# Causal term of the row maximum as four 64-row products in place of two full-array products

**Profile.** How to read it: one execution, slowest core, us unless ns; L and a number is a source line. 1 busy time by engine, 2 the same in 40 slices (tenths; PEclk the granted TensorE clock), 3 DMA queues, 4 the chain that set the end, 5 groups by cost and what they waited for, 6 DMA issues and landing times.

```text
span 156.7 us, 2991 instructions; the slowest of 8 cores (154.8 to 156.7 us)
## 1 busy us (share of the span) xinstructions
PE 137.2 (88%) x1176; PEld 93.9 (60%) x1176; DVE 103.7 (66%) x177; ACT 75.6 (48%) x99; POOL 48.3 (31%) x70
## 2 busy tenths in 40 slices
PE   3028978999999999999999999998999999996990
PEld 0014756676656556567655566666776777884770
DVE  1606895886698769657885969857646155387813
ACT  7504834231112664238963565594798954404130
POOL 5601073100033352005000914539415620035220
PEclk9999999999999999999999999999999999999997
DMA  4898268470000877045003000000000000001111
GB/s 81 225 370 180 81 239 228 164 244 2 0 0 14 304 183 252 0 79 201 0 6 75 2 0 4 0 0 8 4 0 4 0 0 4 0 2 67 67 67 67
DMA packets 9581, 12.64 MB, mean 81 GB/s; under 512 B 856, under 2 KB 7136, under 8 KB 9440
## 3 DMA queue, kind: packets, MB, share of 16 engines
q1 hardware_dynamic: 9568, 12.46, 26.2%
HBM read 4.98 MB, written 1.05 MB: 39 GB/s over the span
## 4 chain that ended last, share of the span: by engine, by line
PE 69%; DVE 11%; ACT 6%; DMA 5%; issue 4%; POOL 2%; SPq 1%; POOLq 0%; DVEq 0%
PE ring L535 13%; PE pv_bank L510 11%; PE ring L456 10%; PE ring L431 9%; PE ring L490 8%; PE ring L465 7%; DMA mod_sb<-mod_w 5%; DVE post_area L822 4%; ACT PT L631 4%; PE ring L559 4%; DVE norm_area L709 3%; PE ring L519 2%; PE pv_bank L379 2%; DVE rmax L769 1%; PE ring L420 1%
## 5 line engine op out<-in xcount | busy, mean ns | idle before, releaser
L631 ACT ACTIVATE PT<-ring 128x1024 f32<-128x1024 f32 x40 | 39.6, 1028 | 16.6 <-PE ring L490 16.4
L769 DVE TENSOR_REDUCE rmax<-ring 128x2 f32<-128x768 f32 (+1 forms) x32 | 33.7, 1086 | 8.2 <-PE ring L465 8.0
L913 POOL TENSOR_SCALAR_AFFINE_SELECT PT<-PT 128x512 f32<-128x512 f32 (+1 forms) x24 | 19.0, 802 | 29.4 <-ACT PT L631 29.2
L456 PE MATMUL ring<-Ks,Qs 64*128 64x256 f32 (+3 forms) x128 | 22.1, 383 | 0.6 <-ACT PT L631 0.4
L510 PE MATMUL pv_bank<-PT,Va 128*32 128x256 f32 (+1 forms) x384 | 20.0, 347 | 0.0
L490 PE MATMUL ring<-Qs,Ks 64*128 64x256 f32 (+1 forms) x192 | 18.5, 305 | 0.3 <-DVE rmax L769 0.3
L431 PE MATMUL ring<-hT,qk_sb 128*128 128x256 f32 x64 | 16.9, 414 | 1.8 <-ACT hT L597 1.8
L761 DVE TENSOR_REDUCE rmax<-ring 128x6 f32<-128x768 f32 x16 | 14.8, 953 | 4.1 <-PE ring L465 4.1
L490 PEld LDWEIGHTS ring<-Qs,Ks 64*128 64x128 f32 x192 | 13.1, 185 | 5.7 <-issue 2.9
L456 PEld LDWEIGHTS ring<-Ks,Qs 64*128 64x128 f32 x128 | 10.8, 184 | 8.3 <-issue 4.5
L431 PEld LDWEIGHTS ring<-hT,qk_sb 128*128 128x128 f32 x64 | 12.8, 208 | 4.7 <-ACT hT L597 2.8
(11 more groups left out here) (80 smaller groups left out, 180.3 us busy)
## 6 DMA issues: line engine op xcount, KB each, us to landing
Ks<-post_area SPq DMA_DIRECT2D x12, 256.0 KB, 2.7
Qs<-post_area SPq DMA_DIRECT2D x12, 256.0 KB, 2.9
xin<-x SPq DMA_DIRECT2D x4, 256.0 KB, 8.5
gated_w<-mod_w SPq DMA_DIRECT2D x1, 1024.0 KB, 11.4
late_sb<-late_w SPq DMA_DIRECT2D x4, 256.0 KB, 7.7
out<-post_area SPq DMA_DIRECT2D x4, 256.0 KB, 2.0
mod_sb<-mod_w SPq DMA_DIRECT2D x1, 512.0 KB, 8.2
gate_sb<-gate_rows SPq DMA_DIRECT2D x2, 256.0 KB, 5.1
```

The lines of the kernel that those rows point to most:

```text
L456: mm(ring[:, banks[par], at:at + w], Qs[b][rows, n, q * P:(q + 1) * P], Ks[b][rows, n, 0:w], start=(at == 0), stop=False, skip_group_check ...
L631: fn(PT[:, k % PT_PAIRS, :, :], pair(("score", s, o, v)), ACT.Exp, scale=SCALE).then_inc(taken["act"], 1)
L769: v.tensor_reduce(out=rmax[:, s, qh, n:H:PAIRS], in_=banks[:, :, 0:(qh + 3) * P], axis=AX.X, op=ALU.max)\
L913: g_.affine_select(out=part, in_=part, compare_op=ALU.is_ge, fill=0.0, base=0, pattern=[[0, 2], [0, heads], [1, P]], channel_multiplier=-1 ...
```

**Old kernel.**

- time, median of 3 runs: 158.6 us (157.79 to 159.08)
- profiled execution: 158.47 us, span of its slowest core 156.7 us
- busy share of the span: PE 88%, PE weight loads 60%, DVE 66%, ACT 48%, POOL 31%
- chain that ended last: PE 69%, DVE 11%, ACT 6%, DMA 5%, issue 4%
- of it, `max` products (L456) and causal products (L465): 10% and 7%
- causal products, first and last start: 29.6 and 102.1 us
- busy from 48 to 64 us: PE 15.83 us, DVE 12.06 us, ACT 8.44 us
- busy from 64 to 80 us: PE 15.63 us, DVE 11.83 us, ACT 10.08 us
- busy from 80 to 96 us: PE 15.61 us, DVE 12.78 us, ACT 7.66 us
- reductions of the maximum: 48 on DVE, 48.5 us busy

**Task.**

```python
h = layernorm(x) * (1 + ca) + sa                  # x: [512, 256]
q, k, v = split(h @ in_proj.T)                    # 16 heads of width 16
scores = q @ k.T / sqrt(16)
scores = where(causal, scores, -inf)
attn = softmax(scores, axis=-1) @ v
x = x + ga * (attn @ out_proj.T)
h = layernorm(x) * (1 + cb) + sb
x = x + gb * channel_mix(h)                       # sigmoid(r) * (relu(k)^2 @ W_v)
```

**Modification.** The causal term of a head is now made in that head's own 64 rows. A full-array product had the 128x128 identity as weights and the mask as moving data. Now a diagonal block of 128 queries by 128 keys is added in two halves of 64 keys each: one product of 64 rows, with weights `mask_q` (64x128) and moving data `mask_k` (64x64), for each head and half. For the two-block steps the moving data are 2x64 columns. GpSimd makes the new constants with twelve selections over 64 partitions each, at its step `mod 0`, in place of two selections over 128 partitions at the start.

```diff
         th_sb = sb("th_sb", [P, EC, B])
         sT = sb("sT", [P, EC, QUARTER])
         ident = sb("ident", [P, P])
-        ident_b = sb("ident_b", [P, P], bf16)
-        mask_b = sb("mask_b", [P, P], bf16)
+        mask_q = sb("mask_q", [P, 2, P], bf16)
+        mask_k = sb("mask_k", [P, 2, HP], bf16)
         gr = sb("gr", [P, 4, P])
         kpat = sb("kpat", [P, 1])
 
...
                     for n in range(2 * b, s + 1):
                         for which in range(2):
                             pe.wait_ge(stack_loaded[n][which], STACK)
-                    pe.wait_ge(mask_ready, 1)
+                    pe.wait_ge(mask_step, 12)
                 free_bank(("max", s, u))
                 banks = PLAN[("max", s, u)][0]
                 n, qb = (u, 0) if j == 0 else (u // 2, 2 + u % 2)
...
                         rows = slice(ROWS * par, ROWS * (par + 1))
                         mm(ring[:, banks[par], at:at + w], Qs[b][rows, n, q * P:(q + 1) * P], Ks[b][rows, n, 0:w],
                            start=(at == 0), stop=False, skip_group_check=True)
-                for par in range(2):
-                    if j == 0:
-
-                        diagonal = ring[:, banks[par], :].rearrange("p (a k) -> p a k", a=2)[:, :, 0:P]
-                        masks = mask_b[:, :].unsqueeze(1).to_broadcast([P, 2, P])
-                    else:
-                        diagonal, masks = ring[:, banks[par], qb * P:(qb + 1) * P], mask_b[:, :]
-                    last = mm(diagonal, ident_b[:, :], masks, start=False, stop=True, skip_group_check=True)
+                for half in range(2):
+                    for par in range(2):
+                        rows = slice(ROWS * par, ROWS * (par + 1))
+                        if j == 0:
+                            blocks = ring[:, banks[par], :].rearrange("p (a k) -> p a k", a=2)
+                            diagonal = blocks[:, :, half * HP:(half + 1) * HP]
+                            masks = mask_k[rows, half, :].unsqueeze(1).to_broadcast([ROWS, 2, HP])
+                        else:
+                            diagonal = ring[:, banks[par], qb * P + half * HP:qb * P + (half + 1) * HP]
+                            masks = mask_k[rows, half, :]
+                        last = mm(diagonal, mask_q[rows, half, :], masks, start=False, stop=True, skip_group_check=True)
                 last.then_inc(filled, 1)
 
             def max_t(s):
...
                                  pattern=[[0, 1]], channel_multiplier=1).then_inc(zeros_ready if n < 3 else kpat_ready, 1)
             g_.memset(powers[:, :], -0.5)
             g_.memset(ident[:, :], 0.0)
-            g_.memset(ident_b[:, :], 0.0)
-            g_.memset(mask_b[:, :], 0.0).then_inc(zeros_ready, 1)
+            g_.memset(mask_q[:, :, :], 0.0)
+            g_.memset(mask_k[:, :, :], 0.0).then_inc(zeros_ready, 1)
             pool.wait_ge(zeros_ready, 5)
             g_.affine_select(out=ident[:, :], in_=ident[:, :], compare_op=ALU.not_equal, fill=1.0, base=0,
                              pattern=[[-1, P]], channel_multiplier=1).then_inc(ident_ready, 1)
-            g_.affine_select(out=ident_b[:, :], in_=ident_b[:, :], compare_op=ALU.not_equal, fill=1.0, base=0,
-                             pattern=[[-1, P]], channel_multiplier=1)
-            g_.affine_select(out=mask_b[:, :], in_=mask_b[:, :], compare_op=ALU.is_ge, fill=NEG, base=0,
-                             pattern=[[-1, P]], channel_multiplier=1).then_inc(mask_ready, 1)
+
+            def masks():
+
+                for a in range(2):
+                    rows, upper, lower = slice(HP * a, HP * (a + 1)), mask_k[HP * a:HP * (a + 1), :, :], mask_k[HP * a:HP * (a + 1), 1, :]
+                    g_.affine_select(out=upper, in_=upper, compare_op=ALU.is_ge, fill=NEG, base=0,
+                                     pattern=[[0, 2], [-1, HP]], channel_multiplier=1).then_inc(mask_step, 1)
+                    for half in range(2):
+                        part = mask_q[rows, half, :]
+                        g_.affine_select(out=part, in_=part, compare_op=ALU.not_equal, fill=1.0, base=-HP * half,
+                                         pattern=[[1, P]], channel_multiplier=-1).then_inc(mask_step, 1)
+                    pool.wait_ge(mask_step, 6 * a + 3)
+                    g_.affine_select(out=lower, in_=lower, compare_op=ALU.is_ge, fill=NEG, base=HP - 2,
+                                     pattern=[[0, HP]], channel_multiplier=-1).then_inc(mask_step, 1)
+                    for k in range(2):
+                        part = mask_q[rows, 1, HP * (1 - k):HP * (2 - k)]
+                        g_.affine_select(out=part, in_=part, compare_op=ALU.is_ge, fill=float(k), base=HP - 2,
+                                         pattern=[[0, HP]], channel_multiplier=-1).then_inc(mask_step, 1)
+                pool.wait_ge(mask_step, 12)
 
             def fill(which, b):
                 if which == 0 and b == 1:
...
 
             def mod(part):
                 if part == 0:
-
+                    masks()
                     for b in range(B):
                         last = g_.memset(Va[b][:, :, :, D:CT], 1.0)
                     last.then_inc(v_ones_ready, 1)
```

More of the change, by code:

```diff
@@ L24 @@
 QUARTER = P // 4
+HP = P // 2
 SCALE = 1.0 / D ** 0.5
@@ L209, in adaln_attention_channel_mix_kernel @@
         LATE = 16 * 4
-        zeros_ready, ident_ready, mask_ready = sem("zeros_ready"), sem("ident_ready"), sem("mask_ready")
+        zeros_ready, ident_ready, mask_step = sem("zeros_ready"), sem("ident_ready"), sem("mask_step")
         kpat_ready, k_filled, q_filled, v_ones_ready = (sem("kpat_ready"), sem("k_filled"),
```

**Effect.** Change in run time: -3.4%.

| | before | after |
|---|---|---|
| median | 158.6 us (157.79 to 159.08, 3 runs) | 152.89 us (152.37 to 154.02, 4 runs) |
| profiled execution | 158.47 us, span 156.7 us | 154.02 us, span 152.3 us |
| PE busy, instructions | 137.2 us, 1176 | 129.8 us, 1272 |
| DVE busy, share of the chain that ended last | 103.7 us, 11% | 103.1 us, 20% |
| PE's share of that chain | 69% | 59% |

The ratio of the mean times, after to before, is 0.9656, 95% interval 0.9568 to 0.9745: faster, by about 5.5 us. One more execution of the kernel before took 175.43 us, in the slow state that the chip has for any kernel, and is left out.

A forecast was written before the change was run, and what follows sets the result against it. TensorE was taken to bound the kernel where the change acts; early and late steps save 2.7 + 3.8 = 6.5 us of it, two thirds of which, 4.3 us, reach the end: 154.3 us, likely between 151.8 and 157.8.

The forecast's parts named there:

- TensorE bounds the stretch: From 48 to 96 us TensorE is busy 47 of 48 us at full clock, VectorE 37; causal products take 15.4 us.
- A change between row tiles and the full array lets what streams run out first: Early-query step: 0.21 us stand between the last causal load's end and the next load, because streams run out first.
- The pause of 0.19 us ahead of a late step's causal loads is such a change: Late-query step of 0.59 us: its 0.19 us pause before the causal loads is a change between row tiles and full array.
- Two heads overlap: After the change all products of a step lie in row tiles; those of two heads can overlap, and weight loads pace it.
- A causal load of 64 rows costs 0.055 us, so an early step takes 0.52 us and a late one 0.41: Maximum steps: 0.055 us per causal load; early step 0.52 us, 0.23 less; late step 0.41 us, 0.18 less.
- Where a full-array step follows, the pause only moves; I take 0.17 and 0.12 us for a step on average: Gain per step taken as 0.17 us over 16 early and 0.12 over 32 late steps: 6.5 us of TensorE.
- A third of it is lost to VectorE, which sets the pace: VectorE's reductions, 0.95 to 1.1 us each, free the banks steps wait for; two thirds of the gain, 4.3 us, reach the end.
- The new constants cost nothing: twelve selections, about 3 us at most: GpSimd's twelve selections, about 3 us at most, fall where it waits 6.2 us, 20 us before use: no cost.
- The way to no gain: each causal load stays exposed at 0.097 us, four cost 0.39: Late step keeps 0.58 us, plus 0.2 us pause behind 16 of 32: 160 us; within 1% 0.14, slower 0.08.

**Why the prediction came out as it did.**

The main cause: the causal products now use the array in the same 64-row format as the products around them. With the products' number and columns left as in the kernel before and only their rows changed to 64, the kernel took 152.4 us, against 158.3 of the kernel before, measured beside it, and 152.89 with the change: rows alone give the whole gain. It lies in the maximum steps, of which there are 48: 16 early ones (head products of two heads and causal terms for two diagonal blocks each) and 32 late ones (one block). The stretch from the first causal product to the last went from 72.6 to 67.5 us.

Two things come with the new format. First, the array no longer changes format inside a maximum step. One column of zeros through the full array, added to each of the 48 steps of the changed kernel, brought it to 157.24 us and the stretch to 71.4 us, while the same column through 64 rows left them at 153.54 and 67.9 us: 3.5 us of the stretch. Second, the causal products of two heads run at once. Halving their columns in the full array of the kernel before, which leaves the format changes, shortened the stretch by 2.3 us of the 5.1. The shares overlap: 2.8 to 3.5 us are the format's and 1.6 to 2.3 us the side by side's, as either is taken first (3.5 also holds what a 128-row weight load costs more than a 64-row one, which was not measured by itself, and 2.3 also holds steps in which the change gained nothing).

The forecast was 154.3 us, between 151.8 and 157.8, faster by over 1% at 0.78; measured were 152.89 us and a ratio of 0.9656. Point by point:

- *TensorE bounds the stretch.* Right. It was busy for 71.6 of the 72.5 us there before, and with VectorE's reductions halved in length the kernel before took 158.09 us: no change.
- *A change between row tiles and the full array lets what streams run out first.* Right as a cost. In an early step the column of zeros through the full array made 0.66 us of 0.41, for a product that adds 0.11 us itself; where a full-array product stands behind the step it added nothing (0.56 us with and without). In the kernel before, the load behind the causal products of an early step came 0.33 us after the first causal load where it changed the format and 0.13 us where it did not; in the changed kernel 0.22 and 0.07 us. The 0.13 us also show that a load of the same format does not wait for the streams before it, as those two products have 512 columns, 0.21 us at 2.4 GHz. That the array is quite empty in the longer pause no row shows. The Trainium skill, TensorEngine Tiling (Array Packing), section Key Properties, says "Mode switching requires drain", and the traces agree: the longer distance stands where the format changes, in either direction. By that rule the steps next to full-array work keep their drain, and they do.
- *The pause of 0.19 us ahead of a late step's causal loads is such a change.* Right for half of it. In the changed kernel 0.10 us of it is left where head products of 384 columns stand before, and 0.15 of 0.24 us behind those of 512 columns, though no format changes there.
- *Two heads overlap.* Right. With two causal products a step in 64 rows, an early step put 1280 columns through in 0.39 us, where one after another they need 0.53 us at 2.4 GHz. The same section of the Trainium skill says that different tiles can load and multiply in parallel.
- *A causal load of 64 rows costs 0.055 us, so an early step takes 0.52 us and a late one 0.41.* Wrong: this term of the sum was mis-sized. I had divided the 0.11 us of a group of two by two. But such a group's time holds the whole record of its last load, 0.097 us, so the two started 0.01 us apart. The four loads of after take 0.12 us with records of 0.095 us, and the next head's load starts 0.07 us after the first of them (0.04 us in a late step). So an early step took 0.41 us: a gain of 0.34 us, not 0.23. Most late ones took 0.33 us (0.39 with 512 columns), a gain of 0.26 us, not 0.18. The records themselves differ by type: bf16 loads show 95 ns where the f32 loads of the same 64x128 show 185 ns. The Trainium skill, TensorE: Matmul & The Clock Gate, section Weight-path perf modes, has a faster load for 128 weights of a type other than FP32, measured at about 2x; the ratio of the two records is of that size, and no run here varies the type alone.
- *Where a full-array step follows, the pause only moves; I take 0.17 and 0.12 us for a step on average.* Right in kind, too coarse in size. An early step with a maximum step behind it gave 0.34 us. One between a full-array product and a projection gave nothing at all (31.16 to 33.64 us with its projection before, 31.76 to 34.24 us after, 2.48 us both): its causal load came 0.09 us earlier, and the load behind it 0.09 us later. One with the product of attention weights and V behind it, which has 32-column tiles, gave 0.2 us (0.75 against 0.55 us). Only 5 of the 16 early steps, but 20 of the 32 late ones, have a maximum or score step behind them. The gain of a seam was put too low and the number of seams too high, and the two errors nearly cancelled: 6.5 us of TensorE forecast, 7.2 us measured as busy time in the stretch. That this sum came so near is luck in part.
- *A third of it is lost to VectorE, which sets the pace.* The share was near: 5.1 of 7.2 us reached the end, 71%, against two thirds. The reason was only partly right. TensorE's idle time in the stretch rose from 0.9 to 3.0 us. Halving the reductions gave back 1.3 us of the stretch, and the idle time was still 2.1 us: the matrix products' waits for VectorE were gone, those for ScalarE's exponentials were 1.7 us. A reduction also takes up to 1.23 us (over 1024 columns), not at most 1.1.
- *The new constants cost nothing: twelve selections, about 3 us at most.* Right in effect. GpSimd made them from 5.5 to 8.9 us, 3.4 us, cleared its other tile by about 10.8 us and still waited 1.8 us for its next input; the first causal product starts at 28.5 us on the mean of the cores, as before.
- *The way to no gain: each causal load stays exposed at 0.097 us, four cost 0.39.* It did not happen; all four take 0.12 us.

**What to carry to other kernels.**

Count how often the matrix array changes its format, not only how many columns and instructions go through it. A short helper product is best put in the row and column format of its neighbours, even if that takes twice as many products: here four causal products in place of two cost 0.3 us over the 48 steps (stretch 67.5 against 67.2 us), and a format change put back into each step 3.5 us. Look at what stands behind each such product: the gain is in the seams between steps of the same format, and a full-array neighbour takes it back, so the order of the steps decides how much there is to win.

In a profile's group of pipelined instructions, do not divide the group's time by its count; take the distance between the starts of what stands before and behind it. And do not take a pause that is no longer printed for one that is gone: 0.10 us stood where 0.18 had.

**What the runs showed of the hardware that was not expected.**

- The distance from the first causal load to the next load depends on whether the format changes, in both directions: 0.33 against 0.13 us behind full-array products, 0.22 against 0.07 us behind 64-row ones (early steps).
- A one-column product of 64 rows that keeps the format is nearly free: 48 of them lengthened the stretch from the first causal product to the last by 0.4 us, 8 ns each, though its record lasts 164 ns.
- Four 64-row bf16 weight loads, for two row tiles in turn, take 0.12 us as a group, hardly longer than the two full-array ones of before (0.11 us).
- The stretch from the first causal product to the last repeats to within 0.1 us over the 8 cores in seven of the eight kernels profiled (in the changed kernel with short reductions one core of eight was 0.3 us longer), while its start varies by up to 4 us. Where a change acts within such a stretch, its length tells differences that the times of whole kernels leave open.
